# A step's wait for its gathered chunk, moved from a group's own number to a register

## What was changed

SP, which only loaded one row in these passes, now loops over the 416 gather groups, waits for each in turn, and raises a semaphore `landed` of that pass by one. The plan gains a fourth row, which holds for each step the gather group of its chunk, counted from 1 and with an offset of 8. TensorE loads four of those numbers at a time and waits on `landed` against the register, in all 55 bodies. GpSimd gets a second wait with an increment ahead of each group: group m waits until group m - 8 has been counted. ScalarE waits on `landed` instead of TensorE's count before it overwrites half of the index buffer.

```diff
+def chunks_of_groups(nc, row, engine, first, count):
+    _, values = nc.values_load_multi_w_load_instructions(
+        row[0:1, bass.ds(first, count)], engines=[engine], min_val=1 + LANDED0, max_val=CHUNKS // GROUP + LANDED0)
+    return values
...
+            nc.vector.tensor_scalar(rows_i[:, 3, :], rows_i[:, 1, :], 9, None, ALU.arith_shift_right).then_inc(*link.next())
+            dve.wait_ge(*link.done())
+            nc.vector.tensor_scalar(rows_i[:, 3, :], rows_i[:, 3, :], 1 + LANDED0, None, ALU.add).then_inc(*link.next())
...
                 wait_apart(pool, mem, used.sem, used.at(CHUNK_USED0 + m - LEAD) + CHUNK_BODY * i)
+                wait_apart(pool, mem, landed, LANDED0 + m - BODY + 1 + CHUNK_BODY * i)
...
             sp.dma_start(slot_row[0:1, :], dram["plan_rows"][2:3, :]).then_inc(loaded.sem, 16)
+            with nc.allow_non_contiguous_dma("one number in four, once per pass"):
+                sp.dma_start(chunk_row[0:1, :], dram["plan_rows"][3:4, :].rearrange("o (g u) -> o g u", u=GROUP)[:, :, GROUP - 1]).then_inc(loaded.sem, 16)
+            sp.sem_inc(landed, LANDED0)
+            with sp.Fori(0, GATHERED_BODIES) as i:
+                for j in range(BODY):
+                    whole = sem[f"gather{j}"]
+                    sp.wait_ge(whole.sem, whole.at(16 * GROUP) + 16 * GROUP * i)
+                    sp.sem_inc(landed, 1)
...
-                act.wait_ge(used.sem, used.at(CHUNK_USED0) + CHUNK_BODY * i)
+                act.wait_ge(landed, LANDED0 + CHUNK_BODY * i)
                 place_indices(i, 1)
-                act.wait_ge(used.sem, used.at(CHUNK_USED0 + CHUNK_BODY // 2) + CHUNK_BODY * i)
+                act.wait_ge(landed, LANDED0 + CHUNK_BODY // 2 + CHUNK_BODY * i)
                 place_indices(i + 1, 0)
...
-                    if gathering:
-                        landed = sem[f"gather{j}"]
-                        pe.wait_ge(landed.sem, landed.at(16 * GROUP) + 16 * GROUP * i)
+                        chunks = chunks_of_groups(nc, chunk_row, PE_ENGINE, i * BODY + j, RING)
...
+                    pe.wait_ge(landed, chunks[j % RING])
...
-            pe.wait_ge(loaded.sem, loaded.at(16))
-            with pe.Fori(0, GATHERED_BODIES) as i:
-                body(i, 0, True)
-            with pe.Fori(0, BODIES - GATHERED_BODIES) as i:
-                body(i, GATHERED_BODIES, False)
+            pe.wait_ge(loaded.sem, loaded.at(32))
+            with pe.Fori(0, BODIES) as i:
+                body(i)
```

More of the change, by code:

```diff
@@ L65 @@
 GATHERED_BODIES = CHUNKS // BSTEPS
+LANDED0 = BODY
 EPS = 1e-5
@@ L177, in constants_and_plan @@
         floor_f = sb("plan_floor_f", [P, TILES + 1])
-        rows_i = sb("plan_rows_i", [PLAN_GROUPS, 3, P], I32)
+        rows_i = sb("plan_rows_i", [PLAN_GROUPS, 4, P], I32)
         count_ps = ctx.enter_context(nc.psum_tensor("plan_count_ps", [P, 512], F32))
@@ L197, in _ @@
             sp.wait_ge(counts_ready.sem, counts_ready.at(5))
-            for a in range(3):
+            for a in range(4):
                 sp.dma_start(dram["plan_rows"][a].rearrange("(g s) -> g s", s=P), rows_i[:, a, :]).then_inc(stored.sem, 16)
-            sp.wait_ge(stored.sem, stored.at(48))
+            sp.wait_ge(stored.sem, stored.at(64))
             sp.dma_start(mem.tile_row[0:1, :], dram["plan_rows"][0:1, :]).then_inc(stored.sem, 16)
             sp.dma_start(mem.start_row[0:1, :], dram["plan_rows"][1:2, :]).then_inc(stored.sem, 16)
-            sp.wait_ge(stored.sem, stored.at(80))
+            sp.wait_ge(stored.sem, stored.at(96))
             sp.wait_ge(loaded.sem, loaded.at(32))
@@ L328, in _ @@
             link.close()
-    loaded.passed(32), iotas.passed(7), counted.passed(3), counts_ready.passed(5), stored.passed(80)
+    loaded.passed(32), iotas.passed(7), counted.passed(3), counts_ready.passed(5), stored.passed(96)
     fetched.passed(16)
@@ L694, in stage_columns, with chunk_gather_program @@
     dve.wait_ge(chain.sem, chain.at(len(pairs)) + len(pairs) * i)
-def chunk_gather_program(nc, mem, table, index_now, rows):
+def chunk_gather_program(nc, mem, table, index_now, rows, landed):
     sem = mem.sems
@@ L727, in gather_pass @@
         slot_row = sb("slot_row", [1, STEPS_P], I32)
+        chunk_row = sb("chunk_row", [1, STEPS_P // GROUP], I32)
         onehot = sb("onehot", [P, RING * GROUP, P])
@@ L734, in gather_pass @@
         used, added, built, index_ready, loaded = sem["used"], sem["added"], sem["built"], sem["index_ready"], sem["load"]
+        landed = mem.landed[tag]
         low = mem.row_i[:, :].bitcast(F32)
@@ L744, in gather_pass @@
         block = ctx.enter_context(nc.Block())
-        block.gpsimd(chunk_gather_program(nc, mem, table, index_now, rows))
+        block.gpsimd(chunk_gather_program(nc, mem, table, index_now, rows, mem.landed[tag]))
         @block.sync
@@ L767, in _, with tally @@
         def _(pe):
-            def tally(j, i, before):
-                pe.wait_ge(hots.sem, hots.at(j + 1 + BODY * before) + BODY * i)
+            def tally(j, i):
+                pe.wait_ge(hots.sem, hots.at(j + 1) + BODY * i)
                 for u in range(GROUP):
@@ L774, in tally, with body @@
                 ins.then_inc(tallied.sem, 1)
-            def body(i, before, gathering):
+            def body(i):
                 for j in range(BODY):
                     if j % RING == 0:
-                        slots = slots_of_steps(nc, slot_row, PE_ENGINE, i * BSTEPS + GROUP * (j + BODY * before), RING * GROUP)
-                    pe.wait_ge(built.sem, built.at(GROUP * (j + 1 + BODY * before)) + BSTEPS * i)
-                    pe.wait_ge(added.sem, added.at(GROUP * (j + 1 + BODY * before)) + BSTEPS * i)
-                    if gathering:
-                        landed = sem[f"gather{j}"]
-                        pe.wait_ge(landed.sem, landed.at(16 * GROUP) + 16 * GROUP * i)
+                        slots = slots_of_steps(nc, slot_row, PE_ENGINE, i * BSTEPS + GROUP * j, RING * GROUP)
+                        chunks = chunks_of_groups(nc, chunk_row, PE_ENGINE, i * BODY + j, RING)
+                    pe.wait_ge(built.sem, built.at(GROUP * (j + 1)) + BSTEPS * i)
+                    pe.wait_ge(added.sem, added.at(GROUP * (j + 1)) + BSTEPS * i)
+                    pe.wait_ge(landed, chunks[j % RING])
                     for u in range(GROUP):
@@ L792, in body @@
                     if count_sources:
-                        tally(j, i, before)
+                        tally(j, i)
             pe.sem_inc(used.sem, CHUNK_USED0)
@@ L840, in gather_pass @@
         sem[f"gather{q}"].passed(16 * CHUNKS // BODY)
-    used.passed(CHUNK_USED0 + groups), added.passed(ADDED0 + GROUP * groups), loaded.passed(16)
+    used.passed(CHUNK_USED0 + groups), added.passed(ADDED0 + GROUP * groups), loaded.passed(32)
     index_ready.passed(1 + 2 * CHUNK_BODIES), sem["dve_chain"].passed(2 * BODIES), built.passed(STEPS + GROUP * lag)
@@ L2160, in allocate @@
     mem.sems = {name: Signal(ctx, nc, name) for name in names}
+    mem.landed = {tag: ctx.enter_context(nc.semaphore(f"landed_{tag}")) for tag in ("rel1", "rel2", "gin1", "gin2", "gin3")}
     return mem
@@ L2168, in program @@
     dram["norm"] = scratch("norm_row", [EDGES_P])
-    dram["plan_rows"] = scratch("plan_rows", [3, STEPS_P], I32)
+    dram["plan_rows"] = scratch("plan_rows", [4, STEPS_P], I32)
     dram["relation_table"] = scratch("relation_table", [NODES_P * R, C])
```

## The computation

```python
# isomorphism layer, three times
msg = x[src] * ew[:, None]
agg = jax.ops.segment_sum(msg, dst, num_segments=x.shape[0])
# relational layer, twice: the table holds one row for each (node, relation)
seg = edge_type * N + dst
sums = jax.ops.segment_sum(x[src], seg, num_segments=R * N)
cnt = jax.ops.segment_sum(jnp.ones((src.shape[0],), x.dtype), seg, num_segments=R * N)
mean = (sums / jnp.maximum(cnt, 1)[:, None]).reshape(R, N, C)
agg = jnp.einsum('rnc,rcd->nd', mean, W)
```

## The kernel as it stood

| what | value |
|---|---|
| median of 3 runs | 17133.83 us (17129.18 to 17140.87) |
| the profiled execution | 17119.74 us, span 17117.9 us |
| POOL busy in the span | 11284.6 us (66%) |
| PE busy | 9359.8 us (55%) |
| DVE busy | 7735.7 us (45%) |
| TensorE clock granted, mean | 0.553 of full speed |
| gathers of the plain passes (L713) | 4992 + 3328, mean 952 and 950 ns |

### One profiled run, no edit

The page is one execution under the profiler, slowest core; times in us unless marked ns, Lnnn a source line. Parts: engine busy times, 40 slices in busy tenths (PEclk is TensorE's granted clock), DMA queues, the critical chain, the costliest instruction groups (busy, mean ns, idle before and its releaser), DMA issues. The chain is left out here.

```text
span 17117.9 us, 229962 instructions
## 1 busy us (share of the span) xinstructions
PE 9359.8 (55%) x45475; PEld 8106.7 (47%) x45476; DVE 7735.7 (45%) x31963; ACT 2341.5 (14%) x5227; POOL 11284.6 (66%) x11857
## 2 busy tenths in 40 slices
PE   3333344333368888854444543333633336688886
PEld 2333343333367777744444433333433334577775
DVE  6333334333343333236666523333233333688888
ACT  0000000000012222220000000000100000466665
POOL 0777765777747777527777457777377774477774
PEclk9555556555567787655555555555555555555555
DMA  2111112111111111101111111111111110222221
GB/s 92 26 26 26 26 23 84 26 26 26 26 31 39 39 39 39 28 17 26 26 26 26 20 25 26 26 26 26 20 26 26 26 26 14 56 66 65 65 65 47
DMA packets 606228, 599.11 MB, mean 35 GB/s; under 512 B 305344, under 2 KB 374769, under 8 KB 605880
## 3 DMA queue, kind: packets, MB, share of 16 engines
q0 software_dynamic: 379152, 418.55, 12.7%
q1 hardware_dynamic: 226728, 176.37, 3.3%
HBM read 516.20 MB, written 77.83 MB: 35 GB/s over the span
## 5 line engine op out<-in xcount | busy, mean ns | idle before, releaser
L713 POOL DMA_INDIRECT gin_rows<-node_table,gin_index_now x4992 | 4753.7, 952 | 2451.3 <-issue 1520.3
L789 PE MATMUL gin_ps<-gin_rows,gin_onehot 128*128 x10560 | 2586.6, 427 | 3714.1 <-DMA gin_rows<-node_table,gin_index_now 3704.1
L789 PEld LDWEIGHTS gin_ps<-gin_rows,gin_onehot 128*128 128x128 f32 x10560 | 2350.5, 328 | 3963.8 <-issue 3963.6
L713 POOL DMA_INDIRECT rel_rows<-relation_table,rel_index_now x3328 | 3161.9, 950 | 1584.8 <-issue 1013.6
L789 PE MATMUL rel_ps<-rel_rows,rel_onehot 128*128 x7040 | 1722.6, 427 | 2572.0 <-DMA rel_rows<-relation_table,rel_index_now 2567.9
L789 PEld LDWEIGHTS rel_ps<-rel_rows,rel_onehot 128*128 128x128 f32 x7040 | 1566.4, 328 | 2728.2 <-issue 2728.1
L672 DVE TENSOR_TENSOR acc<-acc,gin_ps 128x64 f32 x5280 | 1140.0, 216 | 3593.5 <-PE gin_ps L789 3584.0
L621 POOL DMA_INDIRECT msgp_rows<-message_table,msgp_index_now x1764 | 1667.4, 945 | 707.2 <-issue 690.2
L1640 POOL DMA_INDIRECT sheaf_rows<-sheaf_table,sheaf_index_now x1760 | 1699.1, 965 | 554.0 <-issue 522.7
L672 DVE TENSOR_TENSOR acc<-acc,rel_ps 128x64 f32 x3520 | 765.1, 217 | 2766.7 <-PE rel_ps L789 2757.9
L683 DVE TENSOR_SCALAR gin_onehot<-iota,gin_drel_now,gin_weight_now 128x128 f32<-128x128 f32 x5280 | 1825.1, 351 | 0.0
(11 more groups left out here) (354 smaller groups left out, 13821.2 us busy)
## 6 DMA issues: line engine op xcount, KB each, us to landing
gin_rows<-node_table,gin_index_now POOLq DMA_INDIRECT x4992, 2.4
sheaf_places<-places SPq DMA_DIRECT2D x110, 512.0 KB
relation_table<-rel_table SPq DMA_DIRECT2D x52, 1024.0 KB, 4.2
rel_rows<-relation_table,rel_index_now POOLq DMA_INDIRECT x3328, 2.4
msgp_features<-in_features SPq DMA_DIRECT2D x1764, 16.0 KB
msgp_rows<-message_table,msgp_index_now POOLq DMA_INDIRECT x1764
sheaf_rows<-sheaf_table,sheaf_index_now POOLq DMA_INDIRECT x1760
node_table<-mlp_staged SPq DMA_DIRECT2D x52, 128.0 KB, 2.0
```

The source lines that it names most:

```text
L713: nc.gpsimd.indirect_dma_start(out=rows[:, slot * C:(slot + 1) * C], out_offset=None, in_=table, in_offset=bass.IndirectOffsetOnAxis(ap=in ...
L789: ins = nc.tensor.matmul(ps[j % RING][:, u * C:(u + 1) * C], onehot[:, k, :], rows[:, bass.ds(slots[k], C)], start=True, stop=True)
```

## Measured

The edit saved 1.8% of the run time.

The changed kernel takes 16835.62 us (median of 4 runs, 16818.04 to 16839.12) against 17134.03 us before (17129.18 to 17140.87): 298 us less, a ratio of 0.9823 with a 95% interval of 0.9806 to 0.9841. The forecast was 16868 us, 16830 to 16950; the time lies inside, near the low end.

A forecast was written before the change was run, and what follows sets the result against it. The prediction took GpSimd's gathers to bound the passes, with 24 groups left after each last gather. Moving them saves 4 x 49 + 75 = 271 us, about 265 net: 16868 us, 16830 to 16950 eight times in ten.

The forecast's parts named there:

- What bounds the passes: Plain passes run at GpSimd's pace, 5.0 us per group of four gathers; 440 groups need less than 416 times that.
- The sum: Work after the last gather moves under the gathers: 4 x 49 + 75 = 271 us, about 265 net.
- one group behind the last gather: After a pass's last gather, about 7 us until the first add and 2 us for one group remain of 57.9.
- The later end of the first isomorphism pass: Gathers end before 9680, last products about 9765, some 85 us; less 10, about 75 us go.
- the new machinery: SP's extra hop, the numbers' load and the plan's fourth row may give back some 1 us a pass.
- GpSimd's second wait: Ahead of each group's first gather, the added wait should hide in the existing 0.30 us gap, costing nothing.
- The rival: Second wait doesn't hide: 0.3 us on 2,080 groups, 620 us, leaving about 17490 us; slower by over 0.2% given 0.04.

## Review

### Why the prediction was nearly right

**The main cause.** The kernel is 298 us faster because the last 24 of 440 groups of each plain pass, which TensorE and VectorE did after the last gather with GpSimd idle, are now done while it gathers. From the last gather to the last add a pass took 57.9 us (83 in the first isomorphism pass) and takes 10.0 (10.8): 263 us over five passes, the same in two traces of each kernel. With the former wait (for the gather group of TensorE's own number) added to the changed kernel, and all else kept but one loop written as two, the kernel took 17156.4 us against 17139.5 before, and the stretch was 58.4 us again in the second relational pass. With TensorE allowed to run one body of 8 groups ahead of the gathers' order it was 41.9 us and the kernel took 17065.6 us. With the 24 groups left out of the former kernel it took 16850.8 us.

**What bounds the passes.** That GpSimd sets the pace, with TensorE and VectorE having room for the 24 groups, held: it still does 80 gathers in 100 us, and the matmuls in such a stretch rose from 237 to 252.

**The sum.** For the work after the last gather the forecast took off 49 us in each of four passes and 75 us in the first isomorphism pass, 271 in all; 47 to 48 and 72.4 came, 263 in all. It had priced one group behind the last gather; two are left, 16 matmuls in a row. The later end of the first isomorphism pass had been read from windows of 10 us, which was good to 3 us. About 1 us a pass was allowed for the new machinery, a guess with no row behind it; the stretches outside tails, gathers and the sheaf pass grew by 2 to 6 us in all, beside one that varies by 16 us from one execution to another.

**GpSimd's second wait.** That the second wait hides in the gap that each gather has anyway held: the gap ahead of a group's first gather is 304.8 ns on the mean after and 304.7 before. The rival, that it adds another 0.3 us to each of 2,080 groups and so 620 us, falls.

**The step that failed** is the tacit one that all other stretches keep their length. The forecast took off 265 us net and the medians differ by 298, so 33 us were not in it. Two terms were missing. First, the gathers themselves became shorter, by 15 to 21 us over the five passes, without any wait of GpSimd's going: a gather is some 40 to 65 ns longer where VectorE's operations lie at certain distances from its start, and after the change fewer groups lie there, 195 instead of 460 in two passes. With four idle increments on TensorE in the former kernel, which only make the products 0.61 us later, the gather phases lost 39 us. Why the change moves VectorE's adds to a better place is known in part: TensorE's first product starts 2.69 us after the start of a group's fourth gather, where it was 2.62 us before and 2.56 us with the former wait added. Of the 0.13 us between the last kernel and the changed one, 0.11 us come from SP's count to the product: it takes 0.23 us where the wait for the loaded number ends last, and 0.12 us where the former wait does. That this alone would shorten the gathers isn't shown: with one body ahead the first three eighths of each pass have the 0.23 us too, with a start of 2.64 us, and no shorter gathers. Second, the sheaf pass, which the change doesn't touch, was 16 to 18 us shorter in both pairs of traces, with 8 instruction packets fewer and without its pauses of 2.9 us; that this comes from where the code lies is a guess that no run tested.

The two terms together are 32 to 39 us. With the 263 us of the tails, less the 2 to 6 us lost elsewhere, they make 289 to 300 us, and 298 was measured. By luck a part of what was left out is hidden: the forecast had the tails 8 us too long.

### What to carry to other kernels

When a ring is filled in one order and used in another that is stretched by repeats, a wait by position keeps the users behind for the whole loop and leaves the difference as work after the last fill; look at what the filling engine does in the last microseconds of a pass, and count the groups that run while it is idle. A counter kept by an idle engine and waited on by a register is cheap: with it in place and the former order put back, the kernel took 17156.4 us against 17139.5, a ratio of 1.0008 (0.9999 to 1.0018). Price a change by its own stretch, but keep some tenths of a per cent for others: here a shift of two engines against each other moved 15 to 39 us in all, and a later stage that no edit touched 16 to 18 us.

### What the runs showed of the hardware

A gather on GpSimd is lengthened only beside VectorE's work: of 3,487 gathers before the change in whose first 940 ns VectorE did nothing, none took over 960 ns; of the other 4,833, 1,225 did. With the four increments, which move VectorE's work, 181 of 4,824 did. The Trainium skill ("SBUF — State Buffer", section Who interferes with whom) says that VectorE in a two-port mode and GpSimd exclude each other over a shared port pair, and that the one to start first holds it for its whole instruction. The trace agrees that either side can lose (gathers of up to 1047 ns for 944, a build of 510 ns for 340), but the mean price at the worst distances is 40 to 65 ns and the highest about 100, less than a whole build of 340 ns. Which mode VectorE's builds run in no run here shows.

Four semaphore increments on TensorE ahead of a group's products delayed them by 0.61 us, 0.15 us each, while the two instructions of GpSimd's second wait left no mark on its 0.30 us gaps.

The sheaf pass, whose code no edit touched, ran 2246.5 us in one program and 2229 us in the other, with 145 and 137 instruction packets. The Trainium skill ("Runtime: NRT & Kernel Launch", section Instruction fetch mechanics) states that instructions come in blocks of 16 KiB and that a taken branch to a block that isn't held makes the engine wait for it. The packets fit its block size (2.38 MB over 145 is 16.4 KB); that the pauses of 2.9 us are such waits no run here shows.
